# A graph network on one core: SyncE frees its own first buffers, the exponential table is loaded at the loop's head, and q's split and ln_b go through PSUM

## The edit

Four edits, all in pass 0. SyncE gives dst_done its first counts itself, as the first instruction of its part, in place of TensorE. ScalarE runs an exponential of one element ahead of the first slot's waits. q is copied from PSUM once (as bf16) instead of twice; VectorE makes the two differences from PSUM with the scale in the same instruction, and q_r now lies in PSUM. ln_b is copied once into PSUM and read from there.

```diff
+    ln_b = ps_c[0:NP, P:P + D]
+    q_r = ps_k[0][0:NP, 2 * D:2 * D + HALF * D].rearrange("q (h e) -> q h e", e=D)
...
+    warm = sb("warm", [1, 1])
...
-    q = sb("q", [NP, HALF, D])
-    q_r = sb("q_r", [NP, HALF, D])
...
     def sync(sp):
...
+        sp.sem_inc(dst_done, FEED)
         sp.wait_ge(split_done, 3)
...
     def scalar(act):
         act.wait_ge(s.rel_copied, 2)
+        act.wait_ge(s.ones_set, 5)
         act.wait_ge(prep, 6)
         act.activation(own_e[:, :, :], own_s[:, :, :], ACT.Exp).then_inc(own_exp, 1)
 
         def slot(k, it, p, base, rounds, has):
+            if isinstance(it, int) and it == 0 and k == 0:
+                act.activation(warm[:, :], s.eps[0:1, 0:1], ACT.Exp).then_inc(own_exp, 1)
             act.wait_ge(score_done, base + (k + PAR + 1))
...
-                act.activation(q_t[:, :, 0, :], ps_q, ACT.Copy, scale=1.0 / float(np.sqrt(D1)))
-                act.activation(q[:, :, :], ps_q, ACT.Copy, scale=1.0 / float(np.sqrt(D1))).then_inc(q_copied, 1)
-                act.wait_ge(q_split, wi * 3 + 3)
+                act.activation(q_t[:, :, 0, :], ps_q, ACT.Copy, scale=1.0 / float(np.sqrt(D1))).then_inc(q_copied, 1)
+                act.wait_ge(q_split, wi * 3 + 4)
...
-        act.sem_inc(q_copied, 1)
...
     def tensor(pe):
-        pe.sem_inc(dst_done, FEED)
         pe.sem_inc(sum_done, HOTS)
...
-                pe.wait_ge(q_copied, wi + 1)
+                pe.wait_ge(q_split, wi * 3 + 1)
...
+        dve.wait_ge(s.par_more, 16 * 13)
+        dve.tensor_copy(ln_b, s.ln_b[0:NP, :]).then_inc(prep, 1)
+        dve.wait_ge(prep, 7)
...
-                dve.tensor_tensor(xb[:, :, :], x_w, across(s.ln_b[0:NP, :], HALF), ALU.add).then_inc(side_done, 1)
+                dve.tensor_tensor(xb[:, :, :], x_w, across(ln_b, HALF), ALU.add).then_inc(side_done, 1)
...
-                dve.wait_ge(q_copied, wi + 2)
-                dve.tensor_tensor(q_t[:, :, 1, :], q[:, :, :], q_t[:, :, 0, :], ALU.subtract).then_inc(q_split, 1)
-                dve.tensor_tensor(q_r[:, :, :], q[:, :, :], q_t[:, :, 0, :], ALU.subtract).then_inc(q_split, 1)
-                dve.wait_ge(q_split, wi * 3 + 2)
-                dve.tensor_tensor(q_t[:, :, 2, :], q_r[:, :, :], q_t[:, :, 1, :], ALU.subtract).then_inc(q_split, 1)
+                dve.wait_ge(q_copied, wi + 1)
+                for part in (q_t[:, :, 1, :], q_r):
+                    dve.scalar_tensor_tensor(out=part, in0=ps_q, scalar=1.0 / float(np.sqrt(D1)), in1=q_t[:, :, 0, :],
+                                             op0=ALU.mult, op1=ALU.subtract).then_inc(q_split, 1)
+                dve.wait_ge(q_split, wi * 3 + 3)
+                dve.tensor_tensor(q_t[:, :, 2, :], q_r, q_t[:, :, 1, :], ALU.subtract).then_inc(q_split, 1)
...
+        dve.sem_inc(q_split, 1)
```

## What the kernel has to compute

```python
# layer 0: 4 heads of 24
h = (x @ W).reshape(N, 4, 24)
e = leaky_relu(a_src[src] + a_dst[dst], 0.2)
e = exp(e - segment_max(e, dst)[dst])
alpha = e / segment_sum(e, dst)[dst]
out = segment_sum(alpha[:, :, None] * h[src], dst).reshape(N, 96) + gat_bias
z = x + out @ proj_W.T + proj_b
x = layernorm(x + ln_g * layernorm(z) + ln_b)
# layer 1: 8 heads of 12
q, k, v = x @ Wq + bq, x @ Wk + bk, x @ Wv + bv
E = edge_attr @ We + be
score = exp(clip((k[src] * q[dst] / sqrt(12) * E).sum(-1), -5, 5))
x = layernorm(x + segment_sum(v[src] * score, dst) / (segment_sum(score, dst) + 1e-6))
```

## Where the time went without the edit

| | |
|---|---|
| median of 3 runs | 2131.84 us (2131.09 to 2132.08) |
| the profiled execution's own time | 2131.73 us |
| its span | 2129.9 us |
| GpSimd busy | 1576.7 us, 74% |
| TensorE busy | 1484.5 us, 70% |
| VectorE busy | 1413.3 us, 66% |
| ScalarE busy | 530.8 us, 25% |
| gathers of the first pass | 800, 947 ns each (757.7 us) |
| gathers of the second pass | 832, 946 ns each (786.8 us) |

### One profiled run, no edit

One profiled execution on the slowest core, in us unless ns is written; L12 is line 12 of the kernel. 1 busy time (PEld: TensorE's weight loads), 2 busy tenths in 40 slices (PEclk: granted clock), 3 DMA queues, 4 the chain that ended last, 5 costly groups with the idle time before them and its releaser, 6 DMA issues.

```text
span 2129.9 us, 37316 instructions
## 1 busy us (share of the span) xinstructions
PE 1484.5 (70%) x8315; PEld 1361.6 (64%) x8315; DVE 1413.3 (66%) x4402; ACT 530.8 (25%) x1476; POOL 1576.7 (74%) x1669
## 2 busy tenths in 40 slices
PE   7554444444444444444469999999999999999997
PEld 6554444444444443444468888888888888888887
DVE  5676666666666566566566677776777677676776
ACT  3123222222222223223221222222222222222222
POOL 7677777777777777777567777777777777777775
PEclk8555555555555555555555555555555555555555
DMA  7443333333333333333255555655556555555553
GB/s 168 81 85 75 81 73 75 79 74 75 80 74 75 79 74 73 80 75 73 59 143 150 151 148 150 150 149 151 147 151 151 146 152 151 147 151 151 147 152 93
DMA packets 234066, 241.70 MB, mean 113 GB/s; under 512 B 101087, under 2 KB 206847, under 8 KB 234015
## 3 DMA queue, kind: packets, MB, share of 16 engines
q0 software_dynamic: 66560, 126.07, 25.8%
q1 hardware_dynamic: 154130, 103.22, 19.4%
q10 hardware_dynamic: 13325, 11.89, 1.8%
HBM read 227.04 MB, written 13.96 MB: 113 GB/s over the span
## 4 chain that ended last, share of the span: by engine, by line
POOL 30%; issue 11%; DVE 4%; DMA 3%; PE 2%; POOLq 0%; DVEq 0%; ACT 0%; ACTq 0%
POOL room_t L1138 30%; DMA room_t<-T,idx 3%; DVE got L1272 1%; DVE got L1268 1%; DVE msg L1304 1%; DVE sc_a L1275 1%; PE bank L1227 1%; PE bank L1237 0%; DVE hot L1289 0%; POOLq L1135 0%; PE bank L1213 0%; DVE acc L1300 0%; DVE hot_t L1286 0%; POOLq L1136 0%; DVE y L1334 0%
## 5 line engine op out<-in xcount | busy, mean ns | idle before, releaser
L1138 POOL DMA_INDIRECT room_t<-T,idx x832 | 786.8, 946 | 275.6 <-issue 248.0
L759 POOL DMA_INDIRECT got<-T,idx x800 | 757.7, 947 | 249.8 <-issue 238.6
L873 PE MATMUL bank<-hot,msg 128*100 128x40 f32 x1664 | 323.0, 370 | 479.9 <-DVE msg L997 475.7
L873 PEld LDWEIGHTS bank<-hot,msg 128*100 128x100 f32 x1664 | 293.0, 282 | 496.0 <-DVE msg L997 491.7
L1227 PE MATMUL bank<-w_e,attr_t 97*128 97x96 f32 x1664 | 414.0, 431 | 12.9 <-DVE got L1272 9.7
L1227 PEld LDWEIGHTS bank<-w_e,attr_t 97*128 97x128 f32 x1664 | 375.1, 330 | 30.2 <-issue 29.9
L1237 PE MATMUL bank<-hot,msg 128*104 128x40 f32 x1664 | 326.9, 372 | 37.6 <-DVE msg L1304 33.2
L1237 PEld LDWEIGHTS bank<-hot,msg 128*104 128x104 f32 x1664 | 306.9, 290 | 66.4 <-DVE msg L1304 65.6
L1268 DVE TENSOR_TENSOR got<-room_t,bank 128x384 f32<-128x384 f32 x208 | 114.6, 551 | 226.5 <-DMA room_t<-T,idx 225.8
L1213 PE MATMUL bank<-cst,room_e 128*96 128x128 f32 x832 | 222.0, 423 | 6.3 <-ACTq L1165 4.4
L1171 ACT ACTIVATE bank<-sc_c 128x32 f32<-128x32 f32 x208 | 41.8, 201 | 689.9 <-DVE sc_c L1279 619.9
(11 more groups left out here) (163 smaller groups left out, 1748.4 us busy)
## 6 DMA issues: line engine op xcount, KB each, us to landing
dst_b<-REL SPq DMA_DIRECT2D x416, 120.0 KB
room_e<-in_edge_attr_dram SPq DMA_DIRECT2D x208, 192.0 KB
room_t<-T,idx POOLq DMA_INDIRECT x832
got<-T,idx POOLq DMA_INDIRECT x800
win<-QT SPq DMA_DIRECT2D x208, 22.5 KB
T<-kv ACTq DMA_DIRECT2D x25, 168.0 KB
win<-DT SPq DMA_DIRECT2D x208, 1.9 KB
QT<-q_t ACTq DMA_DIRECT2D x25, 126.0 KB
```

What stands on the lines that cost most here:

```text
L759: pool.indirect_dma_start(got[:, g % RING, j, :], None, d.T0, bass.IndirectOffsetOnAxis(ap=s.idx[:, g, j:j + 1], axis=0)).then_inc(gathere ...
L873: ins = pe.matmul(ps_acc[0:ACC0, 0:WIN], msg[:, n % PAR, j, :], hot[:, n % HOTS, j, :], start=(j == 0), stop=(j == QUAD - 1))
L1138: pool.indirect_dma_start(got[:, g % RING, j, :], None, d.T1, bass.IndirectOffsetOnAxis(ap=s.idx[:, g, j:j + 1], axis=0)).then_inc(gathere ...
```

## A guess before measuring

GpSimd's gathers, issued one after another, were taken to set the pace of both passes. 3.4 + 0.7 + 1.3 = 5.4 us at the head and some 0.2 us between the passes gave 2126.2 us, between 2125.0 and 2128.2.

## Timing with the edit

Change in run time: -0.41%.

The changed kernel took 2122.59 us, median of six runs (2122.03 to 2123.20), against 2131.65 us of the kernel before in six runs beside it: 9.06 us less, ratio 0.9959 with a 95% interval of 0.9946 to 0.9972. The profiled execution took 2122.03 us, with a span of 2120.2 us. So the kernel became faster, and by more than the range allowed.

What follows compares the result with a forecast made beforehand.

Steps and rivals of the forecast that it cites:

- the wait at the head of pass 0: Head of the first pass: GpSimd's 6.29 us wait for VectorE's slot 8 message shrinks; 5.4 us won, at most 5.99.
- SyncE's freeing of its own first buffers: Head of pass 0: dst_b loads land during earlier phases, so hot_t starts 3.4 us sooner, plus most of 0.74 us.
- the early table load: Head of pass 0: the 1.28 us load between scores and first exponential goes wholly, as ScalarE idles before it.
- every engine behind it has slack: Both edge passes: GpSimd sets the pace, so only its waits or work between the passes can move the end.
- hidden behind GpSimd: Windows other than between the passes: the gain from dropping q's second copy does not show in the time.
- at no cost: Copy of ln_b: it falls into VectorE's 17.60 us of waiting and costs nothing.
- Some 0.2 us: Between the passes: dropping q's second copy, 0.33 us and overlapping the first, starts VectorE's split some 0.2 us sooner.
- The forecast's fear: Between the passes: splits using PSUM take twice their time, some 0.7 us more; with no head gain, 2132.5 us.

## Review

### Why the prediction fell short

The forecast was 2126.2 us, 5.6 us less than before: 5.4 us at the head of pass 0 and 0.2 us between the passes. The kernel took 2122.59 us, 9.06 us less.

- **Main cause, forecast rightly: the wait at the head of pass 0.** GpSimd, which sets the pace of both passes, waited 6.29 us for VectorE's ninth message before the change and 0.30 us after it. With the two edits of the head alone (SyncE frees its first buffers, ScalarE loads its table early) the kernel took 2126.22 us (ratio 0.9978), and that wait fell to 1.07 us. The forecast gave 5.4 us of a possible 5.99; the runs gave 5.2 for the head alone and 5.99 in the profile of the whole change. SyncE's freeing of its own first buffers is worth 4.2 of it (4.1 forecast: 3.4 and 0.7) and the early table load 1.1 (1.3 forecast).

- **The step that failed: "every engine behind it has slack. So only what makes GpSimd wait, or what lies between the two passes, can move the end."** A gather can also be made longer. Before the change 30 of the 800 gathers of pass 0 took 0.98 to 1.12 us in place of 0.94, each just behind the start of an instruction of VectorE with both inputs in SBUF. GpSimd has no slack in the pass, so each lengthening goes straight to the end: 2.8 us in all. In 28 of the 30 the instruction was the one that reads q_r or the one that reads ln_b; the forecast put the edits of both at nothing inside the pass ("hidden behind GpSimd", "at no cost"). Moving q_r and ln_b to PSUM took the lengthening away. With q's split and ln_b alone changed, the gathers came to 754.9 us in place of 757.7. With q_r alone moved they came to 755.7, and from the first gather of pass 0 to the last it was 2.05 us less.

- **Why it is the place of the operand and not the moment.** With q_r alone moved to PSUM and everything else at its old moment, 15 gathers that started 0.06 to 0.18 us after the last subtraction of the split (the one that reads q_r) all took 0.94 us; with q_r in SBUF, 17 at these distances took 1.00 to 1.12 us. The Trainium skill, page "SBUF — State Buffer", section "Who interferes with whom", says that a VectorE instruction with two SBUF inputs contends with a GpSimd instruction that reads SBUF. By that rule moving one input to PSUM is enough, and the traces agree (a gather reads its indices, idx, from SBUF). The same section of the Trainium skill also says that the order of issue decides who blocks. The traces agree in the main: a gather that starts behind the subtraction waits, and where the gather starts first by 0.01 or 0.02 us, the subtraction takes 0.37 or 0.38 us in place of 0.36. But two inputs in SBUF do not always cost GpSimd time: in the kernel before, 23 gathers started 0.06 to 0.08 us after an instruction that reads n1g and xb, both in SBUF, and took their usual 0.94 or 0.95 us (one 0.96); there VectorE's instruction was the longer one.

- **The hint stood in the trace of before.** The gathers of pass 0 had a mean of 947 ns, and after the change, with the lengthened ones gone, 944. Three nanoseconds, 800 times, on the engine that sets the pace, are 2.4 us. The mean alone does not show it, for the gathers of pass 1 had 946 ns with few lengthened ones; the single durations in the timeline do, 0.98 to 1.12 us among rows of 0.94.

- **Between the passes: the mechanism was right, the term too small.** "Some 0.2 us" was forecast for the dropped copy of q; measured were 0.8 us (23.37 to 22.58). Two windows are finished there, not one, so the copy counts twice, 0.2 us each. The other 0.36 us is a pause of VectorE between the statistics and their aggregation, which the kernels with q_r in SBUF show (0.51 us idle in three traces) and those with q_r in PSUM do not (0.15 us in three traces). What it waits for, no trace here shows. The forecast's fear that the subtractions would take twice their time from PSUM did not come true: they took 0.36 us, against 0.35 to 0.36 before.

- **What stays open.** In the profile of the changed kernel own_e ended at 55.91 us, 3 us earlier than in the profiles of the other kernels with an undelayed head (58.99 to 59.58), which hid the last 0.8 us of wait. How much of that belongs to the change was not tried. The 0.2 us of pass 1 are luck: no edit touches it, and the one gather that took 1.05 us there, behind an addition of VectorE with two SBUF inputs, met none after the change; with the head's edits alone there were three such, of 1.08 to 1.12 us.

### What to carry to other kernels

When one engine's issue sets the pace, look not only at what it waits for but at the spread of its own instruction's durations: a few nanoseconds on the mean, times hundreds, can be a cost with a cause. While GpSimd issues gathers back to back, look for gathers that are lengthened behind a VectorE instruction with both operands in SBUF, and give that instruction one operand in PSUM where a bank has room. Let the engine that uses a buffer first free it itself, and put a table load where its engine idles anyway.

### What the runs showed of the hardware

- How long a gather is held follows the length of VectorE's instruction. Behind an addition recorded with 0.35 us it ended 1.17 us after VectorE's start, behind a subtraction of 0.36 us 1.18 us, and behind one of 0.58 us 1.39 us (once in each of two other runs). With the gather's own 0.944 us taken off, it went on 0.12 to 0.13 us before the recorded end of VectorE's instruction in all three cases. The longest, from the run with the head's edits alone:

```profile
45.21 0.58 DVE L931 TENSOR_TENSOR d_tab<-rest,d_tab 125x400 bf16<-125x400 f32 x1
45.47 1.13 POOL L760 DMA_INDIRECT got<-T,idx  x1 [0.49 <-issue]
```

- The hold goes both ways. In the kernel before, five gathers that started 0.01 to 0.05 us ahead of the last subtraction of the split took 0.94 or 0.95 us, and four of these subtractions took 0.37 or 0.38 us. With the head's edits alone nine such subtractions took 0.37 to 0.43 us, each ending 0.39 us after the gather's start:

```profile
933.74 0.43 DVE L1064 TENSOR_TENSOR q_t<-q_r,q_t 125x192 bf16<-125x192 f32 x1
933.78 0.94 POOL L760 DMA_INDIRECT got<-T,idx  x1 [0.30 <-issue]
```

- The recorded starts alone do not say who waits. Here the gather started 0.04 us behind the subtraction and was not held. With SyncE's edit alone, one that started 0.04 us behind the addition of ln_b was held (1.13 us). And in the kernel before, the first of two instructions that read n1g and xb took 0.35 to 0.37 us where a gather started 0.06 to 0.08 us behind it (23 turns) and 0.32 us in the one turn where none did, while these gathers took their usual time (the row of VectorE holds both instructions):

```profile
202.10 0.59 DVE L1038 SCALAR_TENSOR_TENSOR v<-n1g,inv_dev,xb 125x96 f32<-125x96 f32 x2
202.17 0.94 POOL L759 DMA_INDIRECT got<-T,idx  x1 [0.30 <-issue]
```

- The collision repeats at the same place of many turns, 17 of the 23 splits in pass 0 of the kernel before, behind one instruction alone. VectorE waits for gathers in each turn (196.5 us in sum before its first scores, by the page of before), which ties its place to theirs.

- The granted clock of TensorE can move the head of pass 0 by microseconds. These are the stretches 40 to 50 and 50 to 60 us (length, then busy time of PE, PEld, DVE, ACT and POOL, then PEclk, DMA share and GB/s), before:

```profile
40.00:50.00 10.00, 8.81 (x43) 8.48 (x42) 4.52 (x14) 4.66 (x9) 7.63 (x8) 0.50 0.67 116
50.00:60.00 10.00, 8.67 (x57) 8.28 (x56) 0.00 (x0) 6.08 (x11) 7.55 (x8) 0.77 0.21 44
```

and after:

```profile
40.00:50.00 10.00, 9.78 (x55) 9.69 (x56) 4.43 (x14) 4.90 (x10) 7.58 (x8) 0.60 0.67 108
50.00:60.00 10.00, 5.48 (x51) 5.04 (x50) 2.81 (x9) 6.54 (x14) 7.55 (x8) 0.91 0.46 96
```

TensorE was busy for 8.81 and 9.78 of the ten microseconds from 40 to 50. The same eight products on L377 took 1.87 us at half clock (1.2 GHz) and 1.03 us at full clock (2.4 GHz). The full clock was back for the products at 54.73 us before and for those at 47.92 us after, and own_e ended 3.67 us sooner. Of these, 1.22 us were there already at the first products on L377 (41.44 us before, 40.22 after); the other 2.45 came between these products and own_e. That the clock is their cause is argued from the two durations of the products, not shown by a run.
